# Four-layer graph network on one core: Q, K, V and the first MLP layer as three f32r products of high and low parts, with shared buffers and another order of the second pass

## The diff under test

For Q, K, V and the first MLP layer each f32 operand is split into a high part (the value copied to an f32r tile) and a low part (the rest, also f32r), and the product becomes three f32r products: high with high, high with low, low with high. The weights are split once, between the two passes. The inputs are split for each graph: ScalarE writes the high part, and then DVE subtracts it from the same PSUM tile to write the low one. Both layers use one tile `hT` for their transposed inputs, in place of `a_hT` and `aggT`, and wait for each other's readers (LEAD). `a_at` holds half of the adjacency and is loaded and turned into a mask in two halves; `edge` holds bytes in place of bf16; `rden1` is halved; `b_h` moves into `hsq`, and `b_at` is loaded in two halves. ORDER is another list, with lags of 0 to 3 in place of 0 to 6. The first pass keeps its products.

```diff
@@ -19,6 +19,7 @@
...
 RING = 4
+LEAD = 2
 E_SHIFT, Z_MAX, Y_MIN = 40.0, 95.0, -126.0
@@ -65,26 +66,27 @@
-b.out22:5 a.nat31:3 b.silu3:5 p.klow:3 a.exp20:4 a.nat40:3 a.exp21:4 a.exp30:4 a.headc0:4 a.exp31:4 b.edges:5
...
+a.nat51:1 b.e:3 a.nat60:1 p.sortk:1 a.nat61:1 a.max01:1 b.agg0:2 a.max10:1 a.nat70:1 a.nat71:1 a.div1:2 b.agg1:2
+a.mask1:2 a.max11:1 a.shift:1 b.vt:3 a.exp11:2 a.exp20:2 a.max20:1 b.hid0:2 b.x30:3 a.max21:1 b.hid1:2 b.v30:3
+b.hid2:2 a.load1:1 b.hidc3:3 a.max30:1 b.eye:2 a.load:0 b.x31:3 a.exp21:2 a.scores00:1 b.sumsq2:3 p.rstd:1 b.stats3:3
+a.exp30:2 a.xmid0:2 a.scores01:1 b.hid3:2 a.headc0:2 b.hidc4:3 a.exp31:2 a.max31:1 b.center3:3 a.scores10:1 b.v31:3
...
+b.aggc1:2 a.nat01:0 a.shiftc:1 b.out20:2 a.nat10:0 b.rstd:2 b.out21:2 b.hidc0:2 b.silu1:2 p.qlow:0 b.scale3:2
+b.hidc1:2 a.nat11:0 b.silu2:2 a.exp00:1 b.bias:2 a.bias:1 a.nat20:0 b.out22:2 a.nat21:0 p.klow:0 b.silu3:2 a.nat30:0
+b.out23:2 a.wo0:1 a.nat31:0 a.exp01:1 b.sumsq1:2 a.nat40:0 a.exp10:1 a.wo1:1 a.nat41:0 b.flip30:2 b.edges:2 a.mask0:1
+b.flip31:2 h.head3:3 a.max00:0 a.nat50:0 b.hidc2:2
@@ -111,14 +113,15 @@
...
         ones = sb("ones", P, P)
-        minus_half = sb("minus_half", P, D)
+        minus_half = sb("minus_half", P, T)
         sel3 = sb("sel3", ROW_LOW + H3, H3, P, dt=f32r)
...
         e_shift = sb("e_shift", P, 2)
-        w0_s, wq_s, wk_s, wv_s, wo_s, w3_s = (sb(n, P, K, D) for n in ("w0_s", "wq_s", "wk_s", "wv_s", "wo_s", "w3_s"))
+        w0_s, wo_s, w3_s = (sb(n, P, K, D) for n in ("w0_s", "wo_s", "w3_s"))
+        wq_s, wk_s, wv_s = (sb(n, P, 2, K, D, dt=f32r) for n in ("wq_s", "wk_s", "wv_s"))
         self_at = w0_s[:, :, :].rearrange("p k (b n) -> p (k b) n", n=P)
-        w1_s = sb("w1_s", P, K, HID)
+        w1_s = sb("w1_s", P, 2, K, HID, dt=f32r)
         w2_s = sb("w2_s", P, KH, D)
...
@@ -145,10 +148,10 @@
...
         a_o = sb("a_o", P, T, D)
-        a_at = sb("a_at", P, T, N)
+        a_at = sb("a_at", P, 2, N)
         a_xbo = sb("a_xbo", P, T, D)
         a_h = a_xr
-        a_hT = sb("a_hT", P, K, N)
+        hT = sb("hT", P, 2, K, N, dt=f32r)
         high_parts = sb("high_parts", P, 2, K, N, dt=f32r)
@@ -161,15 +164,13 @@
...
         att1T = sb("att1T", P, K, N)
-        rden1 = sb("rden1", P, K, N)
-        b0_s = rden1[:, 0, 0:D]
+        rden1 = sb("rden1", P, N)
+        b0_s = rden1[:, 0:D]
         x_mid = sb("x_mid", P, T, D)
         b_at = sb("b_at", P, T, N)
-        edge = sb("edge", P, T, N, dt=bf16)
-        b_h = sb("b_h", P, T, D)
-        aggT = sb("aggT", P, K, N)
+        edge = sb("edge", P, T, N, dt=mybir.dt.uint8)
         hid = sb("hid", P, KH, N)
...
@@ -184,6 +185,7 @@
         d_h, d_hT = p3T[:, 2:4, :].rearrange("p a (b d) -> p (a b) d", d=D), p3T[:, 0:K]
+        b_h = hsq[:, 0:2, :].rearrange("p a (b d) -> p (a b) d", d=D)
         hsum = diag[:, :, :].rearrange("p a b -> p (a b)")
...
@@ -205,15 +207,18 @@
...
         c_o, c_sq = two(hsq, 0, 4), two(p3T, 0, 4)
-        c_h, c_hT, c_hs = a_h, a_hT, a_xbo
-        sum_o, sum_sq = b_h, aggT[:, :, :].rearrange("p k (b d) -> p (k b) d", d=D)
+        c_h, c_hT, c_hs = a_h, b_at[:, K:2 * K, :], a_xbo
+        sum_o, sum_sq = x3, b_at[:, 0:K, :].rearrange("p k (b d) -> p (k b) d", d=D)
+        raw = [a_o[:, i * K:(i + 1) * K, :] for i in range(2)]
+        raw.append(diag[:, :, :].rearrange("p (k b) n -> p k (b n)", k=K))
+        raw1 = [att1T[:, :, :].rearrange("p k n -> p (k n)"), a_at[:, :, :].rearrange("p k n -> p (k n)")]
         pair = [ctx.enter_context(nc.psum_tensor(f"pair{i}", [P, 2, N], f32)) for i in range(2)]
         obank = ctx.enter_context(nc.psum_tensor("obank", [P, N], f32))
         bank = [ctx.enter_context(nc.psum_tensor(f"bank{i}", [P, N], f32)) for i in range(3)]
-        n_loads = 18
+        n_loads = 19
         weights_in = signal("weights_in", n_loads, 16)
...
@@ -343,10 +352,12 @@
             def bcast(v, n):
                 return v.rearrange("(a n) -> a n", a=1).broadcast_to([P, n])
-            loads = [(w, s[:, :, :]) for w, s in ((w0T, w0_s), (wqT, wq_s), (wkT, wk_s), (wvT, wv_s), (woT, wo_s),
-                                                  (w3, w3_s), (w1, w1_s), (w2, w2_s))]
+            loads = [(w, s[:, :, :]) for w, s in ((w0T, w0_s), (wqT, raw[0]), (wkT, raw[1]), (wvT, raw[2]), (woT, wo_s),
+                                                  (w3, w3_s), (w2, w2_s))]
             for w, s in loads:
                 sp.dma_start(s, w.rearrange("(k p) n -> p k n", p=P)).then_inc(weights_in.sem, 16)
+            for k in range(K):
+                sp.dma_start(raw1[k], w1[k * P:(k + 1) * P, :]).then_inc(weights_in.sem, 16)
             for v, s in ((b0, b0_s), (bo, bo_s), (b2, b2_s)):
...
@@ -384,8 +395,10 @@
...
             def load_a(g):
-                if not first(g):
+                if first(g):
+                    sp.wait_ge(w_low.sem, 5)
+                else:
                     sp.wait_ge(*lns["a"]["h"].upto(g, 0))
...
@@ -393,15 +406,24 @@
...
                 sp.dma_start(a_xr[:, :, :], nodes(x_res, g)).then_inc(a_x_in.sem, 16)
-                if not first(g):
-                    sp.wait_ge(*a_mask_ok.upto(g, 0))
-                sp.dma_start(a_at[:, :, :], nodes(adjT, g)).then_inc(a_at_in.sem, 16)
+            def load_at(q):
+                def f(g):
+                    if q or not first(g):
+                        sp.wait_ge(*a_mask_ok.upto(g, q))
+                    sp.dma_start(a_at[:, :, :], nodes(adjT, g)[:, 2 * q:2 * q + 2, :]).then_inc(a_at_in.sem, 16)
+                return f
             def load_b(g):
-                if not first(g):
+                if first(g):
+                    sp.wait_ge(c_sums.sem, 2)
+                else:
                     sp.wait_ge(*b_edge_ok.upto(g, 0))
-                sp.dma_start(b_at[:, :, :], nodes(adjT, g)).then_inc(b_at_in.sem, 16)
+                for half in (slice(K, T), slice(0, K)):
+                    sp.dma_start(b_at[:, half, :], nodes(adjT, g)[:, half, :]).then_inc(b_at_in.sem, 16)
             def store(g):
...
@@ -514,7 +536,8 @@
                 def f(g):
                     pool.wait_ge(*a_copied[0].upto(g, U_ST // 2 + h + 1))
-                    pool.wait_ge(*a_mask_ok.upto(g, 1))
+                    if h < 1:
+                        pool.wait_ge(*a_mask_ok.upto(g, 1))
                     half = pT[:, h % 2, 0:2]
                     nc.gpsimd.tensor_tensor(half, half, node_edge[:, 0:2, :], ALU.mult).then_inc(a_masked[0].sem, 1)
...
@@ -589,6 +612,11 @@
             first_pass(act, [(-1, scale_o), (0, scale_lin), (1, copy_hT), (-1, square), (2, norm), (1, copy_rows)])
+            for w, src in zip((wq_s, wk_s, wv_s), raw):
+                nc.scalar.activation(w[:, 0], src, ACT.Copy).then_inc(w_high.sem, 1)
+            for k in range(K):
+                nc.scalar.activation(w1_s[:, 0, k], raw1[k], ACT.Copy).then_inc(w_high.sem, 1)
             def a_take(g, u, dst, func=ACT.Copy, **more):
...
@@ -614,6 +642,14 @@
                 nc.scalar.activation(v1[:, :, 0::2, :], pair[p][:, :, :].rearrange("p a (h c d) -> p (a h) c d", c=2, d=DH1),
                                      ACT.Copy).then_inc(a_copied[p].sem, 1)
+            def a_turn(g):
+                p, n = a_unit(U_HT)
+                act.wait_ge(*a_filled[p].upto(g, n + 1))
+                if not g.below(LEAD):
+                    act.wait_ge(*b_filled[b_unit(V_HID + KH - 1)[0]].upto(g.plus(-LEAD), b_unit(V_HID + KH - 1)[1] + 1))
+                nc.scalar.activation(hT[:, 0], pair[p][:, :, :], ACT.Copy).then_inc(a_turned.sem, 1)
             def a_shift(g):
...
                 nc.scalar.activation(shiftT[:, :], obank[0:H1, :], ACT.Copy).then_inc(o_copied.sem, 1)
@@ -628,13 +664,17 @@
             def a_head(n):
                 def f(g):
+                    if n == 2:
+                        act.wait_ge(*a_divided.upto(g, 1))
+                    if n == 0 and not first(g):
+                        act.wait_ge(*a_divided.upto(g, 0))
                     act.wait_ge(*a_used.upto(g, 2 * n + 2))
...
                         nc.scalar.activation(att1T[to, h * DH1 // P, :], obank[out_row:out_row + DH1, :], ACT.Copy)
-                        last = nc.scalar.activation(rden1[to, h * DH1 // P, :], obank[sum_row:sum_row + DH1, :], ACT.Copy)
+                        last = nc.scalar.activation(rden1[to, :], obank[sum_row:sum_row + DH1, :], ACT.Copy)
                     last.then_inc(o_copied.sem, 1)
...
@@ -665,8 +705,25 @@
...
                 return f
+            def b_agg(j):
+                def f(g):
+                    p, n = b_unit(V_AGG + j)
+                    act.wait_ge(*b_filled[p].upto(g, n + 1))
+                    if j == 0 and (not isinstance(g.loop, int) or g.below(G - LEAD + 1)):
+                        p_, n_ = a_unit(U_V)
+                        act.wait_ge(*a_filled[p_].upto(g.plus(LEAD - 1), n_ + 1))
```

(109 more changed lines are left out.)

## The program it belongs to

```python
def L0(h, adj, W, b, ...):                      # degree-normalised graph convolution, batch norm over all graphs
    A = adj + eye; dis = A.sum(-1) ** -0.5
    out = (dis * A * dis) @ (h @ W.T + b)
    return relu(batchnorm(out)) + res_weight * h

def L1(x, adj, Wq, Wk, Wv, Wo, bo):             # 8 heads of 32, masked softmax
    Q, K, V = x @ Wq.T, x @ Wk.T, x @ Wv.T
    scores = where(adj == 0, -inf, Q K.T / sqrt(32))
    return (softmax(scores) @ V) @ Wo.T + bo

def L2(x, adjacency, epsilon, W1, b1, w, W2, b2):
    agg = epsilon * x + adjacency @ x
    h = silu(rmsnorm(agg @ W1 + b1) * w)        # W1: 256 x 1024
    return h @ W2 + b2

def L3(x, adj, W, a):                           # 4 heads of 64, additive attention
    h = x @ W
    e = leaky_relu(e_i + e_j, 0.2)              # from h and a
    return softmax(where(adj > 0, e, -9e15)) @ h

for layer in (L0, L1, L2, L3):
    h = maximum(layernorm(x), 0)
    x = x + layer(h, adj)
```

## The kernel as it stood

| | before |
|---|---|
| time, median of 3 runs | 4401.8 us (4389.17 to 4404.78) |
| profiled execution | 4386.27 us |
| its span | 4384.4 us |
| TensorE (PE) busy | 4042.7 us, 92% |
| weight load (PEld) busy | 2626.3 us, 60% |
| VectorE (DVE) busy | 3165.4 us, 72% |
| ScalarE (ACT) busy | 2013.5 us, 46% |
| GpSimd (POOL) busy | 1470.7 us, 34% |
| mean granted TensorE clock | 0.95 |
| share of TensorE in the chain that ended last | 68% |

### One profiled run, no edit

How to read it: one execution, slowest core, us unless ns; L and a number is a source line. 1 busy time by engine, 2 the same in 40 slices (tenths; PEclk the granted TensorE clock), 3 DMA queues, 4 the chain that set the end, 5 groups by cost and what they waited for, 6 DMA issues and landing times.

```text
span 4384.4 us, 57129 instructions
## 1 busy us (share of the span) xinstructions
PE 4042.7 (92%) x18658; PEld 2626.3 (60%) x18658; DVE 3165.4 (72%) x5119; ACT 2013.5 (46%) x3073; POOL 1470.7 (34%) x853
## 2 busy tenths in 40 slices
PE   6999768999999999999999999999999999999986
PEld 4777624665666665656666656666565656666565
DVE  4545346787877777778787878777787877778753
ACT  3455334554444444444444444544555444444430
POOL 3444313333333333333233333333333333333310
PEclk9999878999999999999999999999999999999986
DMA  5555323122222222222222221222221222222100
GB/s 176 175 169 180 125 67 76 51 55 52 55 60 62 62 62 62 62 62 62 62 62 62 62 62 43 62 62 62 58 54 50 54 53 62 62 63 63 44 15 10
DMA packets 226143, 307.76 MB, mean 70 GB/s; under 512 B 26144, under 2 KB 127392, under 8 KB 226080
## 3 DMA queue, kind: packets, MB, share of 16 engines
q1 hardware_dynamic: 226080, 306.94, 25.5%
HBM read 155.33 MB, written 50.33 MB: 47 GB/s over the span
## 4 chain that ended last, share of the span: by engine, by line
PE 68%; DVE 11%; issue 9%; POOL 4%; DMA 3%; ACT 3%; SPq 1%; DVEq 0%; POOLq 0%; ACTq 0%
PE obank L1239 10%; PE bank L1361 10%; PE bank L1280 10%; PE pair L1223 6%; PE bank L1267 6%; PE pair L1177 5%; PE bank L1307 3%; DVE minus_max L880 3%; DMA out<-x 3%; PE bank L1326 3%; PE pair L1166 2%; PE pair L1200 2%; PE bank L1334 2%; PE pair L1074 2%; DVE rden L888 1%
## 5 line engine op out<-in xcount | busy, mean ns | idle before, releaser
L519 POOL TENSOR_TENSOR pT<-pT,node_edge 128x1024 f32<-128x1024 f32 x256 | 576.5, 2256 | 706.4 <-ACT pT L596 706.4
L880 DVE TENSOR_REDUCE minus_max<-pair 128x2 f32<-128x1024 f32 x512 | 605.5, 1218 | 119.3 <-PE pair L1200 115.1
L596 ACT ACTIVATE pT<-pair 128x1024 f32<-128x1024 f32 x512 | 510.5, 1025 | 391.7 <-PE obank L1239 276.0
L1361 PEld LDWEIGHTS bank<-v,p3T 128*128 128x128 f32 x4096 | 509.5, 200 | 69.5 <-issue 38.5
L1361 PE MATMUL bank<-v,p3T 128*128 128x65 f32 x4096 | 511.3, 282 | 18.8 <-DVE p3T L1021 18.8
L1239 PE MATMUL obank<-pT,v 128*64 128x512 f32 x2048 | 503.1, 613 | 9.3 <-POOL pT L519 4.8
L465 POOL TENSOR_TENSOR d_rs<-d_ve,minus_half 128x4 f32<-128x4 f32 x32 | 32.2, 1006 | 1407.3 <-DVE d_ve L747 1407.3
L1280 PE MATMUL bank<-aggT,w_s 128*128 128x512 f32 x1024 | 484.2, 601 | 1.4 <-issue 0.7
L1307 PE MATMUL bank<-w_s,hid 128*128 128x256 f32 x2048 | 478.5, 388 | 0.0
L870 DVE TENSOR_TENSOR pT<-pT,node_edge 128x1024 f32<-128x1024 f32 x256 | 408.0, 1594 | 83.7 <-ACT pT L596 81.9
L1307 PEld LDWEIGHTS bank<-w_s,hid 128*128 128x128 f32 x2048 | 382.9, 192 | 79.8 <-issue 33.0
(11 more groups left out here) (176 smaller groups left out, 6519.4 us busy)
## 6 DMA issues: line engine op xcount, KB each, us to landing
pT<-in_adjT SPq DMA_DIRECT2D x32, 1024.0 KB, 5.7
a_at<-in_adjT SPq DMA_DIRECT2D x32, 1024.0 KB, 7.6
q_parts<-high_parts SPq DMA_DIRECT2D x256, 128.0 KB, 2.4
k_parts<-high_parts SPq DMA_DIRECT2D x256, 128.0 KB, 6.4
b_at<-in_adjT SPq DMA_DIRECT2D x32, 1024.0 KB, 7.0
hid<-in_x SPq DMA_DIRECT2D x32, 512.0 KB, 4.4
x_res<-hid SPq DMA_DIRECT2D x32, 512.0 KB, 3.2
pre_bn<-hsq SPq DMA_DIRECT2D x32, 512.0 KB, 5.3
```

Of the source, the lines that this page charges most:

```text
L519: nc.gpsimd.tensor_tensor(half, half, node_edge[:, 0:2, :], ALU.mult).then_inc(a_masked[0].sem, 1)
L596: nc.scalar.activation(dst, pair[p][:, :, :], func, **more).then_inc(a_copied[p].sem, 1)
L880: nc.vector.tensor_reduce(minus_max[:, t, 2 * two_heads:2 * two_heads + 2], pair[p][:, :, :], AX.X, ALU.max, negate=True).then_inc(a_copie ...
L1361: i = nc.tensor.matmul(dst[:, t * w:(t + 1) * w], p3T[:, k, t * P:(t + 1) * P], v3[:, k * H3 + h, :], start=k == 0, stop=k == T - 1)
```

## Forecast, written ahead of the run

The prediction took TensorE to bound the second pass, busy 957 of 1000 us. Its terms, -173 + 16 + 5 = -152 us, gave 4250 us, with 4180 to 4340 in 8 cases of 10.

## Timing with the edit

New time over old: 0.9563, so faster.

| | before | after |
|---|---|---|
| time, median of 4 runs | 4403.3 us (4389.2 to 4406.1) | 4207.9 us (4204.5 to 4212.3) |
| ratio | | 0.9563, 95% interval 0.9539 to 0.9586 |
| profiled span | 4384.4 us | 4209.2 us |
| PE busy | 4042.7 us | 3866.0 us |
| PEld busy | 2626.3 us | 2750.9 us |

What follows compares the result with a forecast made beforehand.

Steps and rivals of the forecast that it cites:

- The products: Second pass, TensorE: three f32r products for a plain one of 512 columns take 0.66 us in place of 0.86, less 0.20.
- The V products: Second pass, V: 16 records of 256 columns become 24, 3.6 us a graph becomes 2.9, less 0.6.
- The added passes of DVE: Second pass: fuller DVE and the first MLP layer's wait for ScalarE, then DVE, take back 0.5 us a graph, 16 us.
- Bytes: Byte mask on DVE, second pass: perhaps 1.2 us more a graph if writing bytes is slower than writing bf16.
- The weights' splitting: Between the two passes: splitting the weights costs some 5 us.
- The rival: Second pass: shared hT and fuller DVE stop TensorE 6 us a graph, about 4420 us; chance of slower 0.06.
- product term: Second pass, Q, K, V and first MLP layer: TensorE saves 5.4 us a graph, 173 us over 32.
- cost term: Second pass: 16 us taken back for TensorE held up by fuller DVE and the longer way to the first MLP layer.

## Looking back

### Why the time came out below the forecast, though in its range

The fall from 4403 to 4208 us is made of three steps, which separate kernels showed. The last four columns are from their traces, in us for one graph, from 1000 to 3900 us: the period, the idle time of TensorE, what half clock cost it (half of the time in which matmuls ran at half clock), and the remainder, which is its work at full clock.

| kernel | time | profiled span | period | idle | half clock | work |
|---|---|---|---|---|---|---|
| before | 4409.9 | 4384.4 | 113.98 | 4.98 | 3.41 | 105.60 |
| new order of the second pass alone | 4278.2 | 4280.1 | 110.73 | 3.76 | 1.37 | 105.61 |
| and shared buffers, byte mask and DVE's low parts, products still plain | 4323.8 | 4329.2 | 112.13 | 4.67 | 1.71 | 105.75 |
| and three f32r products for each plain one: the kernel after | 4207.9 | 4209.2 | 108.31 | 4.59 | 2.02 | 101.70 |

So the outcome has two main causes of about the same size: the order in which TensorE and the others take their steps (132 us by the medians, 104 by the spans) and the cheaper products (116 and 120 us), less 46 to 49 us for what feeds them. The medians add up to 202 us and the spans to 175, with 195 measured; the kernel before is the main reason, as its single times lie between 4381 and 4432 us and the profiled execution took 4386.

**The order had no term. This is the step that failed.** The forecast took TensorE for full (957 of 1000 us busy) and had nothing in its sum for the new order. A busy TensorE isn't one at full clock. In the old order, TensorE waited four or five times within 12 to 14 us of every graph, from the output projection of layer 1 to the aggregation, and stretches at half clock followed: 184.3 us from 1000 to 3900 us, in which records are counted as busy while they take up to twice as long. The new order alone brought that to 71.7 us, and the waits of TensorE from 121 to 93 us; its work at full clock stayed at 105.6 us a graph. That the place of a few steps does this was tested the other way: when 4 steps out of a row of 14 were moved on TensorE alone, from the new order, the same work took 4423.9 us in place of 4278.2, with 259.4 us at half clock. Of its 4.9 us a graph more, 1.7 are idle time and 3.1 the clock. That arrangement isn't the old order, whose own loss is read from its trace. Two lines of the kernel before's trace show what was to be seen beforehand; they are windows of 10 us in one graph (PE busy first, granted clock last but two):

```profile
2147.00:2157.00 10.00, 6.54 (x24) 3.08 (x24) 8.37 (x19) 5.34 (x10) 2.36 (x3) 0.81 0.00 0
2157.00:2167.00 10.00, 9.01 (x26) 5.65 (x25) 6.33 (x7) 0.00 (x0) 4.31 (x2) 0.51 0.42 134
```

After 3.5 us of idle TensorE in the first window, the second is 90% busy at a clock of 0.51. The Trainium skill, page "TensorE: Matmul & The Clock Gate", section "HAM oscillation — how this bites in real kernels", describes a loop whose TensorE waits for a DMA in every iteration, and which falls back to half clock and pays for it each time. This trace agrees that it comes back, with 41 pieces in some 25 graphs, and what stood ahead of it here were waits of at most 2.2 us each, mostly for DVE and ScalarE.

**The products: right mechanism, size too large.** The forecast took an f32r record of 512 columns as 0.22 us, by dividing the 0.65 us of a group of three weight loads by three. But 0.65 us runs from the first start to the last end and holds two intervals and one load: (0.65 - 0.19) / 2 = 0.23 us. In the kernel after, f32r records of 512 columns start 0.227 to 0.233 us apart, and plain ones 0.429. So a product went from 0.858 to 0.69 us, 0.17 less and not 0.20. The V products went from 3.62 to 3.14 us a graph, 0.5 less and not 0.6, with short records 0.12 us apart, as forecast. With all else kept, the three f32r products took 4.05 us a graph off TensorE's work at full clock (105.75 to 101.70), 130 us over 32 graphs, where 173 were forecast. 0.3 us a graph, 10 us, went back to half clock (109.2 us of the 2900, against 88.7 with plain products). That leaves the 120 us between the spans.

**The added passes of DVE: named, but put at the wrong place and priced too low.** The forecast took back 16 us for a fuller DVE and the longer way to the first MLP layer. Without the two passes that write low parts, all else kept, the kernel took 4161.8 us, 46 us less; the step from the new order alone to plain products with the new buffers and these passes cost 46 us as well. That both are 46 suggests that the shared buffers and the halved loads cost next to nothing; no kernel had them alone. The waits that the low part causes stand ahead of K (`hT` from DVE, 19.9 us in 2800), not ahead of the first MLP layer, where the forecast looked. DVE did not become as full as forecast either: 91.0 of 108.3 us a graph, not 97 of 112. The two passes take 2.6 us, but DVE had only 90.5 us before (the forecast had 93.4, from a period that was too long), and some of its short instructions took less time than before: the one on `a_mv` 0.29 us in place of 1.56. What made them shorter stays open.

**Smaller terms.** Bytes cost no more to write than bf16 (1230 against 1218 ns for 128x2048), where up to 1.2 us was allowed for. The weights' splitting, put at 5 us, takes 7.6 us between the passes, but the first product of Q starts only 1.8 us later. A graph took 113.98 us and not 117.6, which entered only the share of DVE.

**The rival, that sharing hT between the layers and the fuller DVE would stop TensorE for 6 us a graph**, did not come: with shared buffers and low parts TensorE's idle time rose by 0.9 us a graph (3.76 to 4.67), and all its waits for hT, 0.8 us a graph, are for the low part. LEAD puts other work between the readers; how much of it is needed no run shows.

The forecast sum, -173 + 16 + 5 = -152 us, came near the -195 us measured because a gain of 132 us without a term stood against a product term that was 57 us too large in time and a cost term 30 us too small. The nearness is luck, and says little for the sum.

### What to carry to other kernels

Where the engine that bounds a kernel also has a clock that falls, look at the granted clock in windows of 10 us along one iteration before pricing a change of order: several short waits close together cost more than their sum (here 1.7 us of waits a graph brought 3.1 us of half clock). When a trace groups records, the interval is (length - one record) / (count - 1). And what TensorE sheds shortens the kernel only while the order still fits: one product in place of three took some 12 us of records from a graph, and only 1 us came out: idle TensorE, mostly waiting for DVE and a DMA, took 5.8 us of it, and half clock 5.0 (one run).

### What the runs showed of the hardware

- f32r records of 512 columns, each with its own weight load, follow each other every 0.227 to 0.233 us at full clock; plain f32 ones every 0.429 us with two records for a product; f32r ones of 256 columns every 0.12 us. The Trainium skill, "TensorE: Matmul & The Clock Gate", section "Back-to-back issue gap", gives N / 2.4 + 2.5 ns for an isolated warm matmul, 216 ns at 512; the f32r record measured here is 5 to 8% longer, and the measurement decides.
- Moving 4 steps of one engine in a row of 14, with the same work, moved the time by 146 us of 4278 (3.4%).
- With no single wait of TensorE longer than 2.2 us, its clock stood at half for 184.3 of 2900 us in the kernel before.
- A mask of 128x2048 written by DVE as uint8 takes 1230 ns, as bf16 1218 ns.
